# Softmax sums of an attention kernel inverted through small transfers within SBUF, and the first probability tile copied by ScalarE

### What is the reference?

```python
scores = jnp.clip(jnp.einsum('bhqd,bhkd->bhqk', q, k), -80.0, 80.0)
scores = jnp.where(causal, scores, -jnp.inf)
weights = jax.nn.softmax(scores / sqrt(d_qk), axis=-1)
attn = jnp.einsum('bhqk,bhkd->bhqd', weights, v)
out = attn.transpose(0, 2, 1, 3).reshape(B, S, H * D_H) @ W_O.T
```

### Which lines change?

For the first 14 of the 16 halves, ScalarE copies the sums from PSUM to SBUF (zT); a transfer moves one row of 512 sums of each head to 64 partitions of 8; VectorE takes the reciprocal of these 128 x 8 elements; a second transfer puts them back into one row for each head, and a third spreads that row over the head's 64 partitions (rzb). Each of the three is two transfers, one for each head, issued by SyncE, which waits for each stage in turn. The two halves of the last pair keep the transposes. The normalise instructions move from slots 1 and 6 to slots 2 and 8. The copy of the first 128 columns into psum_acc, on VectorE before, is done by ScalarE in slot 2.

```diff
@@ -48,7 +48,7 @@
 KB = HALF // P
 STEPS = [(0, kb) for kb in range(KB)] + [(1, kb) for kb in range(2 * KB)]
 NS = len(STEPS)
-NA = NS - 1
+NA = NS - 2
 LEAD = 9
 FIRST_WARM = 21
 NPB = 6
@@ -94,7 +94,7 @@
 
 def added(p, s):
 
-    return NA * p + (max(2, s + 1) if s <= KB else s)
+    return NA * p + (max(1, s) if s <= KB else s - 1)
 
 
 def build(nc, x_in, router_in, ffn_in, kvq_in, qr_in, qs_in, uq_in, uk_in, uv_in, wo_in, cos_in, sin_in, cosr_in, out):
@@ -175,6 +175,8 @@
         qw_now = sb("qw_now", [P, 2, 2, 3, P], F32R)
         bb = sb("bb", [P, NP, D])
         rzT = sb("rzT", [P, HALF // BT])
+        zc = sb("zc", [P, HALF // DL])
+        zr = sb("zr", [P, HALF])
 
 
         ps = [ctx.enter_context(nc.psum_tensor(f"ps{i}", [P, 2, 512], F32)) for i in range(4)]
@@ -236,9 +238,11 @@
         qc_done, qs_done = sem("qc_done"), sem("qs_done")
         scores_done, exp_done, clip_done, mask_done = (
             sem("scores_done"), sem("exp_done"), sem("clip_done"), sem("mask_done"))
-        pv_done, add_done = sem("pv_done"), sem("add_done")
+        pv_done, add_done, copy_done = sem("pv_done"), sem("add_done"), sem("copy_done")
         o_taken, o_done = sem("o_taken"), sem("o_done")
         z_done, zT_ready, rzT_ready, rzb_ready = sem("z_done"), sem("zT_ready"), sem("rzT_ready"), sem("rzb_ready")
+        z_copied, z_gathered, z_inverted = sem("z_copied"), sem("z_gathered"), sem("z_inverted")
+        rz_rows, rz_spread = sem("rz_rows"), sem("rz_spread")
         proj_o, x_attn = sem("proj_o"), sem("x_attn")
 
         block = ctx.enter_context(nc.Block())
@@ -304,6 +308,28 @@
             sp.dma_start(sin[:], sin_in).then_inc(tables, 16)
             sp.dma_start(cosr[:], cosr_in).then_inc(tables, 16)
             experts_loop(0)
+
+            def inverse_sums(z, first):
+
+                zs = zT[:].rearrange("p a b -> p (a b)")
+                sp.wait_ge(z_copied, z + 1)
+                for h in range(2):
+                    sp.dma_start(zc[h * DL:(h + 1) * DL, :], zs[h * DL:h * DL + 1, :]).then_inc(z_gathered, 16)
+                sp.wait_ge(z_inverted, z + 1)
+                if not first:
+                    sp.wait_ge(rz_spread, 32 * z)
+                for h in range(2):
+                    sp.dma_start(zr[h * DL:h * DL + 1, :], zc[h * DL:(h + 1) * DL, :]).then_inc(rz_rows, 16)
+                sp.wait_ge(rz_rows, 32 * z + 32)
+                if not first:
+                    sp.wait_ge(o_done, z)
+                for h in range(2):
+                    sp.dma_start(rzb[h * DL:(h + 1) * DL, :, :].rearrange("p a b -> p (a b)"),
+                                 zr[h * DL:h * DL + 1, :].unsqueeze(1).to_broadcast([1, DL, HALF])).then_inc(rz_spread, 16)
+
+            inverse_sums(0, True)
+            with sp.Fori(0, 2 * NP - 3) as i:
+                inverse_sums(i + 1, False)
             sp.wait_ge(scores_done, NS * NP)
             experts(1)
             experts_loop(1)
@@ -609,9 +635,9 @@
                     if s == 0 and first:
                         pe.wait_ge(v_ready, 1)
                     if s == 0 and not first:
-                        pe.wait_ge(zT_ready, 2 * p - 1)
+                        pe.wait_ge(z_copied, 2 * p - 1)
                     if s == KB and not first:
-                        pe.wait_ge(zT_ready, 2 * p)
+                        pe.wait_ge(z_copied, 2 * p)
                     values(s)
 
                 def slot(p, par, s, more):
@@ -659,6 +685,7 @@
                         pe.wait_ge(qc_done, 2 * p + 4)
                         unit(3, 1 - par, pair_ps[3])
                     if s == 7:
+                        pe.wait_ge(copy_done, p + 1)
                         pe.wait_ge(add_done, added(p, KB - 1))
                         pe.wait_ge(o_taken, 2 * p + 1)
                         sums(0, sums_ps[0])
@@ -813,6 +840,13 @@
                     sc.wait_ge(pv_done, NS * p + (KB if qt == 0 else NS))
                     o = oT[:, bass.ds(p, 1), qt * HALF:(qt + 1) * HALF].rearrange("p a w -> p (a w)")
                     nc.scalar.copy(o, ps[2][:, qt, :]).then_inc(o_taken, 1)
+
+                def copy_sums(z, out, first):
+
+                    sc.wait_ge(z_done, z + 1)
+                    if not first:
+                        sc.wait_ge(z_gathered, 32 * z)
+                    nc.scalar.copy(zT[:].rearrange("p a b -> p (a b)"), out).then_inc(z_copied, 1)
 
                 nc.scalar.activation(table[:, 0:1], ident[:, 0:1], ACT.Exp).then_inc(table_used, 1)
                 normalise_attention(0, 0, HT)
@@ -846,6 +880,8 @@
                     if s + 2 < NS or more:
 
                         before = s + 2 - NPB
+                        if before == 0:
+                            sc.wait_ge(copy_done, p + 1)
                         if before >= 0:
                             sc.wait_ge(add_done, added(p, before))
                         elif not first:
@@ -856,11 +892,20 @@
                         high(3, 3, 0)
                     if first and s == 1:
                         keys_high(1)
+                    if s == 2:
+                        sc.wait_ge(mask_done, masked(p, 0))
+                        if not first:
+                            sc.wait_ge(z_done, 2 * p - 1)
+                        nc.scalar.copy(psum_acc[:, 0, :, 0:P], pr[:, 0, :, 0:P]).then_inc(copy_done, 1)
                     if s == 2 and not first:
                         take(p - 1, 1)
                     if s == 10 and (type(p) is not int or p + 2 < NP):
                         sc.wait_ge(unit_done, 6 * p + 6)
                         stage(p + 2, par)
+                    if s == 4 and not first:
+                        copy_sums(2 * p - 1, sums_ps[1], False)
+                    if s == 8 and more:
+                        copy_sums(2 * p, sums_ps[0], first)
                     if more and s == 1:
                         nope(p + 1, 0, pair_ps[0])
                     if more and s in (4, 10):
@@ -1157,24 +1202,26 @@
 
                     qt, kb = STEPS[s]
                     q0, w = columns(s)
-                    if qt == 1 and kb == 0:
+                    if kb == 0:
                         return
                     ve.wait_ge(clip_done, clipped(p, s))
                     if diagonal(s):
                         ve.wait_ge(mask_done, masked(p, s))
                     a, v = psum_acc[:, qt, :, q0:HALF], pr[:, s % NPB, :, 0:w]
-                    if kb == 0:
-                        nc.vector.tensor_copy(psum_acc[:, qt, :, 0:P], v[:, :, 0:P]).then_inc(add_done, 1)
-                    elif kb == 1:
+                    if kb == 1:
                         before = pr[:, (s - 1) % NPB, :, q0:HALF]
                         nc.vector.tensor_tensor(a, before, v, ALU.add).then_inc(add_done, 1)
                     else:
                         ve.wait_ge(add_done, added(p, s - 1))
                         nc.vector.tensor_tensor(a, a, v, ALU.add).then_inc(add_done, 1)
 
+                def invert_gathered(z):
+                    ve.wait_ge(z_gathered, 32 * z + 32)
+                    nc.vector.reciprocal(zc[:], zc[:]).then_inc(z_inverted, 1)
+
                 def turn(z, out):
 
-                    ve.wait_ge(z_done, z + 1)
+                    ve.wait_ge(z_done, 2 * NP - 1 + z)
                     nc.vector.transpose(zT[:].rearrange("p a b -> p (a b)"), out).then_inc(zT_ready, 1)
 
                 def invert(z):
@@ -1188,7 +1235,10 @@
 
                 def normalise(p, z, qt):
                     ve.wait_ge(o_taken, z + 1)
-                    ve.wait_ge(rzb_ready, z + 1)
+                    if type(z) is int and z >= 2 * NP - 2:
+                        ve.wait_ge(rzb_ready, z + 3 - 2 * NP)
+                    else:
+                        ve.wait_ge(rz_spread, 32 * z + 32)
                     o = oT[:, bass.ds(p, 1), qt * HALF:(qt + 1) * HALF].rearrange("p a w -> p (a w)")
                     nc.vector.tensor_tensor(o, o, rzb[:].rearrange("p a b -> p (a b)"), ALU.mult).then_inc(o_done, 1)
 
@@ -1213,10 +1263,8 @@
                     if first and s == 1:
                         query_low(2, 2, 0)
                         query_low(3, 3, 0)
-                    if s == 4 and not first:
-                        turn(2 * p - 1, sums_ps[1])
-                    if s == 9:
-                        turn(2 * p, sums_ps[0])
+                    if s == 9 and not more:
+                        turn(0, sums_ps[0])
                     if more and s in (2, 6):
                         with_cos(p + 1, s // 6, pair_ps)
                     if more and s in (4, 8):
@@ -1236,25 +1284,25 @@
                     if s == 0 and not first:
                         add(p - 1, NS - 2)
                         add(p - 1, NS - 1)
-                    if s == 1 and not first:
+                    if s == 2 and not first:
                         normalise(p - 1, 2 * p - 2, 0)
-                    if s == 4 and not first:
-                        invert(2 * p - 1)
```

(20 more changed lines are left out.)

### Where does the old version spend its time?

One profiled execution on the slowest core, in us unless ns is written; L12 is line 12 of the kernel. 1 busy time (PEld: TensorE's weight loads), 2 busy tenths in 40 slices (PEclk: granted clock), 3 DMA queues, 4 the chain that ended last, 5 costly groups with the idle time before them and its releaser, 6 DMA issues.

```text
span 507.6 us, 8697 instructions
## 1 busy us (share of the span) xinstructions
PE 485.6 (96%) x2740; PEld 367.7 (72%) x2740; DVE 450.6 (89%) x964; ACT 242.9 (48%) x388; POOL 86.2 (17%) x80
## 2 busy tenths in 40 slices
PE   7999999998789999999999999999999999999995
PEld 6879898997566565555556555646588979999985
DVE  6689989989889989999999999999765889989886
ACT  3374444444766555545565655544301364444441
POOL 1233425390110000000000000000000033525310
PEclk9999999999999999999999999999999999999999
DMA  7932111000000000000000000000220001111002
GB/s 250 421 118 64 41 41 41 0 2 1 1 0 2 1 0 2 1 0 0 0 0 0 0 0 0 0 0 3 83 63 21 2 27 57 41 41 41 0 1 85
DMA packets 8521, 18.43 MB, mean 36 GB/s; under 512 B 1072, under 2 KB 2096, under 8 KB 8368
## 3 DMA queue, kind: packets, MB, share of 16 engines
q1 hardware_dynamic: 7776, 17.04, 9.9%
q10 hardware_dynamic: 720, 1.07, 0.6%
HBM read 17.06 MB, written 1.05 MB: 36 GB/s over the span
## 4 chain that ended last, share of the span: by engine, by line
PE 57%; DVE 29%; issue 9%; ACT 3%; DVEq 2%; DMA 1%; ACTq 0%
PE ps L249 15%; PE ps L250 14%; PE ps L251 14%; PE ps L675 6%; DVE psum_acc L1173 5%; PE ps L564 4%; DVE q_lo L1138 3%; DVE x L1018 3%; DVE qu L1132 3%; DVE pr L1152 2%; PE ps L572 2%; DVE pr L1148 2%; PE ps L541 1%; DVE psum_acc L1170 1%; PE ps L450 1%
## 5 line engine op out<-in xcount | busy, mean ns | idle before, releaser
L808 ACT ACTIVATE pr<-ps 128x1024 f32<-128x1024 f32 (+1 forms) x96 | 77.1, 812 | 94.4 <-PE ps L251 93.8
L1018 DVE SCALAR_TENSOR_TENSOR x<-ps,g_now,x 128x256 f32<-128x256 f32 x256 | 106.0, 476 | 14.9 <-PE ps L251 14.7
L335 POOL TENSOR_TENSOR w_hi<-w_raw,ones 128x512 fp32r<-128x512 f32 x28 | 29.7, 1061 | 341.7 <-DVE g L1003 265.6
L249 PE MATMUL ps<-w_hi,m_hi 128*128 128x256 f32 x288 | 82.3, 286 | 3.5 <-DVE m_lo L958 3.3
L250 PE MATMUL ps<-w_lo,m_hi 128*128 128x256 f32 x288 | 81.4, 283 | 0.0
L251 PE MATMUL ps<-w_hi,m_lo 128*128 128x256 f32 x288 | 81.3, 282 | 0.0
L564 PE MATMUL ps<-pr,vv 128*64 128x512 f32 (+3 forms) x384 | 73.8, 500 | 3.8 <-DVE pr L1152 2.6
L730 ACT ACTIVATE mm<-ps 128x512 f32<-128x512 f32 x72 | 43.1, 598 | 63.0 <-PE ps L251 59.2
L958 DVE TENSOR_TENSOR m_lo<-mm,m_hi 128x512 fp32r<-128x512 f32 x72 | 65.2, 906 | 6.1 <-ACT m_hi L736 5.3
L736 ACT CAST m_hi<-mm 128x512 fp32r<-128x512 f32 x72 | 44.7, 621 | 54.2 <-PE ps L251 53.9
L249 PE MATMUL ps<-q_hi,kk_hi 128*128 128x512 f32 (+2 forms) x160 | 64.3, 402 | 1.9 <-DVE q_lo L1138 1.2
(11 more groups left out here) (120 smaller groups left out, 745.3 us busy)
## 6 DMA issues: line engine op xcount, KB each, us to landing
w_raw<-in_ffn SPq DMA_DIRECT2D x34, 256.0 KB, 2.6
wo<-in_wo SPq DMA_DIRECT2D x1, 2048.0 KB, 13.4
out<-x SPq DMA_DIRECT2D x8, 128.0 KB, 1.8
x<-in_x ACTq DMA_DIRECT2D x2, 256.0 KB, 4.4
x<-in_x SPq DMA_DIRECT2D x2, 256.0 KB, 4.2
w_raw<-in_ffn ACTq DMA_DIRECT2D x2, 256.0 KB, 3.8
uq<-in_uq SPq DMA_DIRECT2D x1, 512.0 KB, 5.4
uk<-in_uk SPq DMA_DIRECT2D x1, 512.0 KB, 6.2
```

Of the source, the lines that this page charges most:

```text
L249: nc.tensor.matmul(o, ah, bh, start=start, stop=False, skip_group_check=True)
L335: nc.gpsimd.tensor_tensor(w_hi[:, slot, :], w_raw[:, slot, :], ones[:, 0:1].to_broadcast([P, EW]), ALU.mult).then_inc(w_cut[f], 1)
L808: nc.scalar.activation(pr[:, s % NPB, :, 0:w], scores_of(s), ACT.Exp, scale=SCALE).then_inc(exp_done, 1)
L1018: nc.vector.scalar_tensor_tensor(out=x[:, t, :], in0=unit_out(m, b), scalar=0.5 if j is None else g_now[:, t, j:j + 1], in1=x[:, t, :], op ...
```

### How long did it take before?

| what | value |
|---|---|
| time, median of 3 runs (lowest to highest) | 509.73 us (509.35 to 509.75) |
| the profiled execution: its own time, its span | 509.62 us, 507.6 us |
| PE (TensorE), share of the span busy | 485.6 us, 96% |
| DVE (VectorE) | 450.6 us, 89% |
| ACT (ScalarE) | 242.9 us, 48% |
| chain that ended last, by engine | PE 57%, DVE 29%, issue 9%, ACT 3% |
| that chain passes the same score matmul of three pairs at | 205.78, 233.41 and 261.03 us |
| granted clock of TensorE | 0.998 |
| DMA during the pairs of heads | none to speak of (1 to 3 GB/s) |
| issue to landing of transfers: 128 KB out, 256 KB of expert weights, 256 KB of x, 512 KB of uk | 1.8, 2.6, 4.2 to 4.4, 6.2 us |

### What happened to the run time?

The kernel now needs 15.9% more time.

| | before | after |
|---|---|---|
| time, median | 509.74 us (509.35 to 510.69) | 590.77 us (589.66 to 591.73) |
| ratio, 95% interval | | 1.1586 (1.1559 to 1.1612) |
| span of the profiled execution | 507.6 us | 587.8 us |
| PE busy, DVE busy | 485.6, 450.6 us | 510.9, 432.5 us |
| granted clock of TensorE, mean | 0.998 | 0.935 |

The changed kernel is 81 us slower.

A forecast was written before the change was run, and what follows sets the result against it. VectorE sets the pace, TensorE half a microsecond behind and the bound after the change; of 3.1 us freed a pair only TensorE's 0.55 us waits are gained, 3.9 us over seven pairs, giving 505.9 us, between 503.6 and 509.4.

The forecast's parts named there:

- the price of this hop: Between slot 6's reciprocal and slot 8's normalise: two hops, landings 1.8 us (128 KB) and 2.6 us (256 KB), fit 4.6 us.
- A second step: Transfer waits: only slots 6 to 8 were priced, 4.4 us against 4.6, a short stall covered by VectorE's new slack.
- The rival that the prediction named: Each hop takes 4.4 us like loads of x; VectorE stalls 4.2 us a pair; 514.4 us; chance of slower 0.10.
- The forecast gain: In the pairs of heads, VectorE's 3.1 us relief gains only TensorE's waits: 0.55 us in each of seven pairs, 3.9 us.
- the bound: In each pair VectorE falls to about 24 us of 27.5, so TensorE, its work unchanged, sets the pace.
- ScalarE's copy: Copy of about 0.28 us a pair moved off VectorE; ScalarE's 1.4 us additional work fits into its idle time.
- a few tenths: ScalarE's copy in slot 4, shortly before TensorE needs its bank back, may cost a few tenths.

### Why was the prediction wrong?

**The main cause is the last transfer.** The change spreads one row of 512 reciprocals over 64 partitions for each head, by a transfer that reads the same partition 64 times; of the two transfers of a half the first landed in 6.3 to 6.4 us and the second in 8.8 to 9.1. The multiplication of the output waits for it on VectorE, 14 times 7.0 us, 97.9 us in all, and holds the clips and masks behind it that TensorE needs. VectorE's work fell by 18.1 us, and 97.9 - 18.1 = 79.8 us is the growth of the span (80.2 us). With the spread reading one row from each of 64 partitions, it landed in 2.3 us and the kernel took 509.98 us beside 510.68 for the kernel before: the whole loss was gone. (That kernel keeps the chain of transfers and waits, but spreads rows of a table and leaves out the multiplication by the reciprocals; so do the others below whose source rows were changed.)

**The step that failed** was the price of this hop. The prediction took it from loads and stores of the device memory of the same size, 2.6 us for 256 KB, and put it with 1.8 us for the hop ahead of it against 4.6 us of other work. The hop ahead took the 1.8 us that was assumed (1.76 us); the spread took 9.4 us from its first issue to its last landing, 3.6 times its price. From the first issue after a reciprocal to the multiplication it was 11.8 us, in which two issues of 0.5 us, put at nothing, also lie. The size of a transfer did not tell its time; which partitions its source lies in did. A second step failed with it: the prediction priced the wait only for the odd half of a pair (its second). For the even half, whose reciprocal and multiplication are four slots apart, it named no wait, but VectorE stood 41.1 of the 97.9 us there: between a reciprocal at 288.77 us and its multiplication at 300.93 VectorE had other work for only 6.3 us. The rival that the prediction named, hops of 4.4 us and 514.4 us, was the right mechanism with a fraction of the price.

**Why the spread is slow.** Not because one partition is read again and again: with each head's row read from two partitions (0 and 32, 64 and 96) the kernel still took 590.18 us. With the two chosen as 0 and 4, 64 and 68, and nothing else changed, it took 544.82 us, VectorE's wait fell from 95.4 to 52.3 us, and the four transfers were through in 6.3 us in place of 9.4. So it is which partitions the source lies in that sets the time: 0 and 32 gave nothing over 0 alone, 0 and 4 did, as if some partitions shared a way to the DMA engines. The Trainium skill, SBUF — State Buffer, section Door 1: The DMA port swizzle, states the map: 16 ports, partitions 0 and 32 on one, 64 and 96 on another, 4 and 68 on two more. By that rule the spread drew on two of 16 ports, the slow pair of rows on the same two, the fast on four; the three traces agree. The same section of the Trainium skill gives a port 27.2 GB/s, from which an estimate for 128 KB is 4.8 us. Measured, the first transfer of a half took 6.3 - 1.7 = 4.6 us beyond the 1.7 us in which the smallest transfers land, which is close to that estimate. The second, issued 0.55 us later, landed 3.0 us behind the first, though its row lies on another port by that map; why the two did not run side by side is not shown.

**The rest was a wait in order, not traffic.** With the even halves multiplied three slots later and the transfers unchanged (7.6 us), VectorE's wait fell by 37.3 us and the kernel took 560.38 us. TensorE's clock did fall in the stalls; in one of them TensorE stood for a mask from 280.49 to 284.54 us, and this is the stretch from 283 us on (length, PE, PEld, DVE, ACT and POOL busy, clock, DMA):

```profile
283.00:290.00 7.00, 3.77 (x11) 1.57 (x12) 6.78 (x12) 1.94 (x3) 0.00 (x0) 0.50 0.00 0
```

The clock granted is half, 1.2 GHz. But VectorE is busy for 6.78 of the 7 us, and TensorE for 3.77: here the slower matmuls were not what the kernel waited for. Nor were they in the whole: apart from its waits for the spread VectorE was idle for 587.8 - 432.5 - 97.9 = 57.4 us, and for 507.6 - 450.6 = 57.0 us in the kernel before.

**The forecast gain was there, and was hidden.** The prediction said that VectorE's relief would give back only TensorE's waits, 3.9 us over seven pairs. With the slow spread taken away, five pairs took 134.3 us in place of 137.3, and TensorE was busy for 107.37 of the 107.49 us of the last four: it had become the bound, as forecast. The gain was not spread as forecast: four pairs gained 0.5 to 0.8 us each, and the first of the five, 26.8 us with and without the change, nothing. The last pair was a mistake of its own: there VectorE has no queries of a next pair to prepare, comes to its reciprocal sooner, and stood 3.5 us for the first transfer of the chain and 1.8 us for the spread. The last pair took 4.5 us longer, 2.8 of them in a stretch in which TensorE's granted clock had fallen (0.63 from 362 to 368 us, 1.00 before). With the reciprocal and the multiplication of the odd half put one and two slots later in the last pair, the waits fell to 0.5 us, the clock stayed at 1.00, and the kernel took 506.20 us beside 510.53, ratio 0.9926 (0.9899 to 0.9953), or 4.3 us. That this is near the forecast 3.9 us is in part luck: in the trace of this kernel the five pairs gave 2.7 us of it and the last pair 1.5, not 0.55 us in each of seven.

**ScalarE's copy** was harmless, as said: alone it made 510.95 us, ratio 1.0002 (0.998 to 1.0024). The 0.26 us that it takes from VectorE in each pair did not shorten the pair, so VectorE's busy time alone was not the pace. The gain came only with the transposes gone as well; the transposes gone without this copy was not run. ScalarE's other new work, the copy of the sums out of TensorE's bank, for which the prediction allowed a few tenths, held TensorE seven times in the changed kernel, 9.5 us in all, and not once in the kernel with the fast spread.

### What carries over to other kernels?

Price a transfer within SBUF by where its source lies, not by its bytes: a row spread from one partition took 6.3 us, and 8.8 to 9.1 for the second of two, where the same bytes from 64 partitions took 2.3. Before a chain of transfers replaces work on an in-order engine, add the chain up to the instruction that needs it, and put that instruction so many slots later, in each place of the schedule by itself: in the last round, with less work between, the same distance in slots is less time. A test source of the same shape, read from other partitions, shows at once which part of the price is the source's.

### What did the runs show of the hardware that was not expected?

- SyncE spent about 0.55 us on each issue of a transfer (median 555 ns for the spread). Four issues in place of two put the last one 1.9 us behind the first.
- An issue can itself stand: the longest issue of a gather (the first transfer of the chain) took 4322 ns in the changed kernel, where the spread before it was still on its way, and at most 598 ns where the spread landed in 2.3 us.

```profile
L317 SPq DMA_DIRECT2D zc<-zT x28: 463/597/4322, 169.5 to 421.2; - x28
```

- Which partitions two of the source rows lie in, 32 and 96 or 4 and 68, was worth 45 us of 590 in this kernel.
- Still open: why the second of two transfers whose rows lie in partitions 0 and 64 landed 3.0 us behind the first, and how fast the spread is from eight or sixteen rows of a head, which was not tried; nor was a kernel that first brings the reciprocals themselves to more partitions.
